# A cross-attention and expert kernel: the spreading of the routes on 128 rows, and the first batch's work in another order on three engines

## The edit

Rows 64 to 127 of `comb_t` and of `pick` are added, so that the spreading matmul has 128 rows in place of 64; GpSimd fills `comb_t` with zeros, by a copy of `warm`, before ScalarE and VectorE write its first 64 rows. In the first batch, ScalarE takes the deviation before the keys, the query before the second deviation, the transposed maxima before the weights of unit 0, and the query of batch 1 before the last group of exponentials. VectorE takes the reciprocal and its two normalised tiles before the copy of `wq_hi`, low xn of batch 0 before the moments of batch 1, and the low query before the maxima. TensorE takes the low part of the shifted scores of groups 0 to 2 ahead of batch 1's transposes.

```diff
@@ -132,8 +132,8 @@
         local_head = sb("local_head", [P, HPG, HD])
         neg_pick = sb("neg_pick", [P, HG, P])
         neg_pick_r = sb("neg_pick_r", [P, HG, P], F32R)
-        pick = sb("pick", [PARTS * EXPERTS, NEAR * P])
-        pick_r = sb("pick_r", [PARTS * EXPERTS, NEAR * P], F32R)
+        pick = sb("pick", [P, NEAR * P])
+        pick_r = sb("pick_r", [P, NEAR * P], F32R)
 
 
         k_hi = sb("k_hi", [P, B * KEYS], F32R)
@@ -181,7 +181,7 @@
         chosen = sb("chosen", [P, B, TPB, EXPERTS])
         ch_sum = sb("ch_sum", [P, B, TPB])
         comb = sb("comb", [P, B, TPB, EXPERTS])
-        comb_t = sb("comb_t", [PARTS * EXPERTS, SEQ], F32R)
+        comb_t = sb("comb_t", [P, SEQ], F32R)
         comb_rows = sb("comb_rows", [EXPERTS, T])
 
 
@@ -252,6 +252,7 @@
         heads_set = sem("heads_set")
         neg_pick_set = sem("neg_pick_set")
         smax_set = sem("smax_set")
+        comb_pad_set = sem("comb_pad_set")
         pads_set = sem("pads_set")
         pick_set = sem("pick_set")
         xb_ready = per_batch("xb_ready")
@@ -534,6 +535,7 @@
             deviation(0, 2, 4, 2)
             for pair in range(10, 13):
                 low_weights(pair)
+            nc.gpsimd.tensor_copy(comb_t[:], warm[:]).then_inc(comb_pad_set, 1)
             step(nc.gpsimd.memset(pick[:], 0.0))
             step(nc.gpsimd.affine_select(out=pick[:], in_=pick[:], compare_op=ALU.not_equal, fill=1.0, base=0,
                                          pattern=[[-2, NEAR], [-1, 2], [0, INTER]], channel_multiplier=1))
@@ -647,21 +649,22 @@
 
             act.wait_ge(eps_set, 1)
             load_table(ACT.Sqrt)
+            deviation(0)
             act.wait_ge(kv_done, 1)
             nc.scalar.activation(k_hi[:], k_ps[:, 0:B * KEYS], ACT.Identity, bias=part("bk")).then_inc(k_hi_ready, 1)
-            deviation(0)
             normalise(0, (2, 3))
             evacuate(row(xn_hi, 0), xn_bank[0][:], xn_t_done[0], 1, xn_hi_ready[0])
+            query(0)
             deviation(1)
-            query(0)
             normalise(1, range(TPB))
             load_table(ACT.Exp)
             evacuate(row(xn_hi, 1), xn_bank[1][:], xn_t_done[1], 1, xn_hi_ready[1])
+            evacuate(row(smax_t, 0), smax_bank[0][:], smax_t_done[0], 1, smax_t_ready[0])
             high_weights(0)
-            evacuate(row(smax_t, 0), smax_bank[0][:], smax_t_done[0], 1, smax_t_ready[0])
-            for g in range(HG):
+            for g in range(HG - 1):
                 exps(0, g)
             query(1)
+            exps(0, HG - 1)
             high_weights(6, 7, 8)
             evacuate(stretch(att_t, 0, 0, 2), att_bank[0][0][:, 0:2 * P], att_t_done[0], 1, att_t_ready[0])
             high_weights(9)
@@ -691,6 +694,7 @@
             silu(4)
             up_out(4)
             high_weights(15, 16)
+            act.wait_ge(comb_pad_set, 1)
             evacuate(comb_t[0:EXPERTS, :], router_bank[0][0:EXPERTS, :], comb_rows_done[0], 1, comb_hi_ready)
             silu(5)
             up_out(5)
@@ -924,25 +928,25 @@
 
             dve.wait_ge(x_in[0], 16)
             moments(x, stats, mv, 0).then_inc(var_ready[0], 1)
+            reciprocal_deviation(0)
+            normalise(0, (0, 1))
             dve.wait_ge(small_in_s[0], 16)
             step(nc.vector.tensor_copy(wq_hi[:], part("wq")))
-            reciprocal_deviation(0)
-            normalise(0, (0, 1))
             dve.wait_ge(k_hi_ready, 1)
             nc.vector.scalar_tensor_tensor(k_lo[:], k_ps[:, 0:B * KEYS], part("bk"), k_hi[:].bitcast(F32),
                                            ALU.add, ALU.subtract).then_inc(kv_read, 1)
             nc.vector.tensor_tensor(wq_lo[:], part("wq"), wq_hi[:].bitcast(F32), ALU.subtract).then_inc(small_hi_ready, 1)
+            low_of(row(xn_lo, 0), row(xn_hi, 0), xn_bank[0][:], xn_hi_ready[0], 1, xn_lo_ready[0])
             dve.wait_ge(x_in[1], 16)
             moments(x, stats, mv, 1).then_inc(var_ready[1], 1)
-            low_of(row(xn_lo, 0), row(xn_hi, 0), xn_bank[0][:], xn_hi_ready[0], 1, xn_lo_ready[0])
             dve.wait_ge(kv_done, 2)
             dve.wait_ge(small_in_s[1], 16)
             nc.vector.tensor_tensor(v_rep[:], v_ps[:, 0:B * P].rearrange("p (b f) -> p b f", b=B),
                                     part("bv").unsqueeze(1).broadcast_to([P, B, P]), ALU.add).then_inc(kv_read, 1)
             reciprocal_deviation(1)
+            query_low(0)
             for t in range(TPB):
                 score_max(0, t)
-            query_low(0)
             low_of(row(xn_lo, 1), row(xn_hi, 1), xn_bank[1][:], xn_hi_ready[1], 1, xn_lo_ready[1])
             step(nc.vector.tensor_copy(gate_hi[:], part("gate")))
             nc.vector.tensor_tensor(gate_lo[:], part("gate"), gate_hi[:].bitcast(F32),
@@ -1243,20 +1247,20 @@
             scores(0, 0)
             scores(0, 1)
             shifted_high(0, 0)
+            shifted_low(0, 0)
+            shifted_high(0, 1)
             scores(0, 2)
-            shifted_high(0, 1)
+            shifted_low(0, 1)
             scores(0, 3)
+            shifted_high(0, 2)
+            shifted_low(0, 2)
             pe.wait_ge(xn_act_ready[1], TPB)
             turn(xn_bank[1], xn, 1, 0, 4).then_inc(xn_t_done[1], 1)
             for t in range(TPB):
                 turn_max(0, t)
             query_high(1)
-            shifted_low(0, 0)
-            shifted_low(0, 1)
             shift(0, 0)
             shift(0, 1)
-            shifted_high(0, 2)
-            shifted_low(0, 2)
             shift(0, 2)
             query_low(1)
             head_sums(0, 0, 0)
```

## What the kernel has to compute

```python
x = x + attention(layernorm(x), ctx, ctx)    # q = xn @ Wq + bq; 16 heads; softmax over 32 keys; @ Wo + bo
yn = layernorm(x)
s = sigmoid(yn @ gate_w.T)
# groups of 4 experts: the 4 best of 8 groups by max(s + bias), then the 6 best experts in them
tw = s[chosen] / sum(s[chosen]) * 2.5
routed = sum(tw[e] * (silu(yn @ Wg[e].T) * (yn @ Wu[e].T)) @ Wd[e].T for e in chosen)
shared = (silu(yn @ Sg.T) * (yn @ Su.T)) @ Sd.T
out = x + routed + shared
```

## Where the time went without the edit

| | us |
|---|---|
| median of 3 executions | 128.98 (128.16 to 131.25) |
| the profiled execution | 128.06 |
| its span | 126.3 |
| TensorE matmuls busy | 114.5 (91%) |
| TensorE weight loads busy | 84.1 |
| VectorE busy | 86.0 (68%) |
| ScalarE busy | 73.4 (58%) |
| GpSimd busy | 84.5 (67%) |

### Its profile

The page is one execution under the profiler, slowest core; times in us unless marked ns, Lnnn a source line. Parts: engine busy times, 40 slices in busy tenths (PEclk is TensorE's granted clock), DMA queues, the critical chain, the costliest instruction groups (busy, mean ns, idle before and its releaser), DMA issues. The chain is left out here.

```text
span 126.3 us, 1755 instructions
## 1 busy us (share of the span) xinstructions
PE 114.5 (91%) x517; PEld 84.1 (67%) x517; DVE 86.0 (68%) x214; ACT 73.4 (58%) x138; POOL 84.5 (67%) x90
## 2 busy tenths in 40 slices
PE   5859998999799999999999989959999899999970
PEld 2334786889477887766758578648777677877730
DVE  0696999984107853478497499997179969779900
ACT  4157857267899469446839935517356664555502
POOL 6768989955049999896444378545758788587520
PEclk9999999999769999999999999999999999999998
DMA  3999400000000000266561000000456656600002
GB/s 105 278 394 429 196 0 0 0 8 0 0 0 0 8 3 0 60 208 201 206 210 49 0 0 8 0 0 21 147 204 193 211 192 212 243 18 0 0 0 83
DMA packets 6009, 12.27 MB, mean 97 GB/s; under 512 B 1072, under 2 KB 1328, under 8 KB 5872
## 3 DMA queue, kind: packets, MB, share of 16 engines
q1 hardware_dynamic: 5856, 12.03, 27.9%
q10 hardware_dynamic: 144, 0.13, 0.3%
HBM read 11.50 MB, written 0.66 MB: 96 GB/s over the span
## 5 line engine op out<-in xcount | busy, mean ns | idle before, releaser
L515 POOL TENSOR_TENSOR q_lo<-h,q_hi 128x512 fp32r<-128x512 f32 x30 | 42.1, 1410 | 22.8 <-ACT q_hi L643 22.7
L626 ACT ACTIVATE act_g<-bank 128x512 f32<-128x512 f32 x34 | 20.3, 597 | 26.9 <-PE bank L1009 23.9
L923 DVE TENSOR_TENSOR h<-routes,raw_w 128x512 f32<-128x512 f32 x27 | 28.2, 1055 | 7.3 <-DMA routes<-route_rows_dram 3.7
L1005 PE MATMUL bank<-yn_hi,w_hi 128*128 128x512 f32 x68 | 29.0, 426 | 0.0
L1009 PE MATMUL bank<-yn_lo,w_hi 128*128 128x512 f32 x68 | 27.4, 403 | 0.0
L1006 PE MATMUL bank<-yn_hi,w_lo 128*128 128x512 f32 x68 | 27.3, 402 | 0.0
L903 DVE TENSOR_TENSOR raw_w<-bank,act_g 128x512 f32<-128x512 f32 x27 | 18.4, 683 | 12.1 <-ACT act_g L626 10.3
L643 ACT ACTIVATE q_hi<-h 128x512 fp32r<-128x512 f32 x30 | 18.8, 626 | 5.2 <-PE bank L1009 3.3
L494 POOL TENSOR_TENSOR w_lo<-raw_w,w_hi 128x384 fp32r<-128x384 f32 (+1 forms) x17 | 17.0, 1019 | 6.7 <-ACT w_hi L619 6.3
L1005 PEld LDWEIGHTS bank<-yn_hi,w_hi 128*128 128x128 f32 x68 | 13.1, 192 | 3.3 <-issue 1.0
L1009 PEld LDWEIGHTS bank<-yn_lo,w_hi 128*128 128x128 f32 x68 | 13.1, 192 | 3.2
(11 more groups left out here) (139 smaller groups left out, 164.1 us busy)
## 6 DMA issues: line engine op xcount, KB each, us to landing
routes<-route_rows_dram SPq DMA_DIRECT2D x54, 128.0 KB, 2.9
raw_w<-weights_dram SPq DMA_DIRECT2D x2, 576.0 KB, 7.3
raw_w<-weights_dram SPq DMA_DIRECT2D x1, 1152.0 KB, 11.9
raw_w<-weights_dram SPq DMA_DIRECT2D x1, 960.0 KB, 9.6
routes<-x_tok_dram SPq DMA_DIRECT2D x2, 256.0 KB, 3.7
small<-small_dram SPq DMA_DIRECT2D x1, 288.0 KB, 5.9
small<-small_dram SPq DMA_DIRECT2D x1, 257.0 KB, 3.2
out_t_dram<-att_t SPq DMA_DIRECT2D x1, 256.0 KB, 3.7
```

What stands on the lines that cost most here:

```text
L515: nc.gpsimd.tensor_tensor(h_lo[i % 2], product_of(n), h_hi[i % 2].bitcast(F32), ALU.subtract).then_inc(h_lo_ready, 1)
L626: nc.scalar.activation(act_g[n % 2][:], gate_bank[n % 2][:], ACT.Silu).then_inc(silu_ready, 1)
L923: nc.vector.tensor_tensor(h[n % H_BUFS][:], route, gu(n), ALU.mult).then_inc(h_ready, 1)
L1005: nc.tensor.matmul(out, lhs_t[0], rhs[0], start=start, stop=False)
```

## Measured

Run time went up by 2.0%.

| | before | after |
|---|---|---|
| median us | 128.70 (128.16 to 131.25, 4 executions) | 130.66 (130.27 to 132.01, 4 executions) |
| ratio, after to before | | 1.0204 (95%: 1.0164 to 1.0244) |
| the profiled execution, us (its span) | 128.06 (126.3) | 130.63 (128.9) |

The change makes the kernel 2.0% slower; whether it is over 2% is open, as the interval has 2% inside.

The account below looks back on a forecast made before the run. It took a chain carried by VectorE to set the pace at batch 0's start, GpSimd to feed the gated products, then TensorE's clock to set the price. Sum: 128.98 - 0.5 + 0.2 - 0.7 = 128.0 us, range 126.2 to 129.6.

Parts of the forecast that it names:

- The front of batch 0: Start of batch 0: the low query fills some 0.5 to 0.7 us of VectorE's idle 1.02 us; 0.5 us won.
- The earlier query of batch 1: ScalarE's high query of batch 1 comes 2 us earlier, but the maxima of batch 1 wait for VectorE all the same.
- The 128 rows: Spreading matmuls on TensorE: full rows may avoid clock losses around the 64-row spreads, saving a median 0.7 us.
- the copy: GpSimd's extra 128x512 pass before its work from 38.4 us: about 1 us, mostly taken up by idle time; 0.2 us charged.
- The stretch at 0.58 in 33 to 36 us: TensorE busy without gaps: at a clock of 0.58 there it loses about 1.6 us, at 1.00 nothing.
- The forecast's sentence on the other side: TensorE at low clock one more stretch, GpSimd's full 1 us on the path: about 130.5 us; over 2% slower 0.04.

## Review

### Why the prediction was wrong

The forecast was 128.0 us, in a range of 126.2 to 129.6 us; measured were 130.66 us, 2.0% slower.

**The main cause** is TensorE's clock in the middle of the attention. The new order brings TensorE's work forward against VectorE's, on which it depends (on ScalarE the query of batch 1 before the last exponentials; on TensorE the low shifted scores before batch 1's transposes). TensorE runs dry before the third scores matmul of batch 1: it idles 1.33 us in one piece, where it was 0.18 us. About 1.6 us later the granted clock is at 0.50, for some 3 us, and the projection and the keys' matmuls that VectorE waits for take about twice as long. With six useless matmuls put into that idle time, and nothing else altered, the kernel took 128.86 us instead of 130.66 us (ratio to the kernel before 1.0014 instead of 1.0204), and the clock stayed at 1.00. From the first maximum of batch 1 to the logits it took 12.06 us, as in the kernel before, and the changed kernel 13.42 us. With the new order and the old 64 rows the kernel took 131.22 us, and 14.73 us for that part.

**The front of batch 0 was to win 0.5 us, by a low query that fills idle time of VectorE.** This is the step that failed: the sum had the idle time filled and no price for what the order does to the others. In the kernel with the new order and the old 64 rows, VectorE was indeed 0.7 us earlier behind the low query and the maxima, counted from x; it then waited 0.96 us for the high xn of batch 1, since TensorE's transposes of batch 1 now stand behind the low shifted scores. At the first maximum of batch 1 it was 0.3 us behind the kernel before, and at the logits, with TensorE's clock at 0.50 in between, 3.0 us.

**The earlier query of batch 1 was to change nothing, as its maxima wait for VectorE.** That is right for VectorE, but the same fact helps to leave TensorE idle. This swap alone, in the kernel before, made TensorE's wait 0.45 us instead of 0.18 us, and the time 129.05 us (ratio 1.0030, 0.9988 to 1.0071): a loss can't be told from none. It takes the rest of the order to make the gap of over 1.3 us; which part of the rest wasn't separated.

**The deviation of batch 1 behind the query was overlooked, and little hangs on it.** In the changed kernel's profile VectorE waited 1.72 us for it, and the maxima began at 13.21 us, not 11.44. But TensorE's early matmuls ran at the low clock there, and so the query came late. In the kernel with the new order and the old rows, where they ran at the high one, VectorE didn't wait, and the maxima began at 11.58 us. In two kernels with the old order at that place and a slow start of the matmuls they began at 13.14 and 12.36 us. So most of these 2 us is a difference between executions and not between the orders. With that swap alone undone the changed kernel took 130.23 us; 0.6% came back at best estimate, with overlapping intervals.

**The 128 rows were to save 0.7 us at the median, by steadier clock, and the copy to cost 0.2 us.** With the rows alone the kernel took 128.19 us, ratio 0.9964 (0.9921 to 1.0006): 0.5 us at best estimate, and not told from none. The profiles are clearer. From the logits to the end of the span it is 92.4 us in all five profiled kernels with 128 rows, and 92.9 to 93.2 us in the three with 64: 0.4 to 0.8 us, near the size forecast. The reason given isn't borne out, as no profile has a fall of the clock around the spreads; what full rows do save is told in the last section. The copy took 0.61 us on GpSimd, not about 1 us, and no loss from it shows.

**The stretch at 0.58 in 33 to 36 us was read rightly as TensorE's loss, but hardly any of it is the kernel's.** The three matmuls of the logits, the six after them and four transposes take TensorE 4.0 us before and 2.5 us after, which is 1.5 us against the 1.6 us of the forecast (the row itself, 0.42 of 3 us, gives 1.3 us). But of the five kernels with 128 rows two have such a stretch behind the logits and three don't, and all take 92.4 us from there to the end. The forecast's sentence on the other side, one more stretch at the low clock, GpSimd's full 1 us on the path and about 130.5 us, has the first half of the mechanism and not the second; that its time fits so well is in part luck. It got a chance of 4% for slower by over 2%, which looks small, though the measured interval doesn't say which side of 2% the truth is on.

**What stays open.** The slow start of TensorE's matmuls around 9 us comes in kernels of either order, each profiled once, and no run shows what decides it. Nor is it shown what in the kernel before makes some executions take over 130 us, as none of these was profiled. With the gap filled, all ten executions were at 127.64 to 129.40 us. In its profile the logits are 1.6 us late, counted from x, all of it ahead of the first maximum of batch 1, against 1.1 us with the 128 rows alone; how often the new order brings the slow start isn't known.

### What to carry to other kernels

When an order is changed so that one engine gets its work earlier, ask at once where it will then stand idle, and for how long in one piece: in this kernel TensorE's gap grew from 0.18 to 1.33 us, and its clock was at 0.50 soon after. Follow each operation moved on one engine to who waits for it on the others, in the order of their queues; a reciprocal ahead of the maxima is only as early as the deviation that feeds it. To test such a loss, fill the gap with matmuls of no use before rearranging anything: here it took one line, left the wait as it was and took the low clock away. And before a time in one profile is put down to a change, see how the same place varies between kernels that don't differ there: counted from x, the start of the maxima varied by 1.5 us at one and the same order.

### What the runs showed of the hardware

**Gaps of 0.45 to 1.5 us were followed by the low clock, but not every such gap was.** Before the third scores matmul of batch 1 TensorE idled 1.33 us (in two kernels), 1.49 and 1.51 us, and each time the clock was at 0.50 within 0.5 to 2 us of the gap's end; in one run that was so with 0.45 us. Against that, the kernel before idles longer at its start and its matmuls then run at full pace:

```profile
7.43 0.74 PE L1014 MATMUL bank<-ident,routes 128*128 128x128 f32 x4 [1.68 <-DVE routes L766]
9.26 0.40 PE L1006 MATMUL bank<-xn_hi,wq_lo 128*128 128x512 f32 x1
9.50 0.39 PE L1220 MATMUL bank<-warm 128*128 128x512 bf16 x1
```

After the same gap of 1.68 us the kernel with the 128 rows alone started these two matmuls 0.43 us apart. And gaps of 0.42 and 0.52 us just ahead of the logits are in all eight profiles: in four the clock fell around them, in four it stayed at 1.00. So the length of one gap doesn't settle it.

**The column of the granted clock and the pace of the matmuls can differ.** The same two matmuls in the kernel with the gap filled, and the stretch that they are in:

```profile
9.16 0.63 PE L1010 MATMUL bank<-xn_hi,wq_lo 128*128 128x512 f32 x1
9.59 0.65 PE L1224 MATMUL bank<-warm 128*128 128x512 bf16 x1
...
9.00:10.00 1.00, 1.00 (x4) 0.44 (x3) 0.96 (x6) 0.00 (x0) 0.00 (x0) 1.00 1.06 444
```

They start 0.43 us apart, while the column says 1.00. It is so in the rows alone and in the query of batch 1 alone, too; in the changed kernel the same spacing stands beside 0.50. It is worth while to hold the column against the starts.

At the low level matmuls of 512 columns start 0.43 us apart (in the changed kernel at 26.72 and 27.15 us), at the high one 0.23 us. The Trainium skill, "TensorE: Matmul & The Clock Gate", in its Part 1, gives two levels, 1.2 and 2.4 GHz, and 426.7 ns from start to start at 512 columns in the lower one; these rows agree.

**A matmul with 64 rows among others with 128 costs more than its slot.** The weight loads of the kernel before, around the second spread:

```profile
51.96 0.19 PEld L1009 LDWEIGHTS bank<-yn_lo,w_hi 128*128 128x128 f32 x1
52.51 0.18 PEld L1198 LDWEIGHTS bank<-comb_t,pick_r 64*128 64x128 f32 x1 [0.37 <-issue]
52.93 0.19 PEld L1005 LDWEIGHTS bank<-yn_hi,w_hi 128*128 128x128 f32 x1 [0.24 <-issue]
```

and of the changed kernel:

```profile
55.44 0.19 PEld L1013 LDWEIGHTS bank<-yn_lo,w_hi 128*128 128x128 f32 x1
55.67 0.19 PEld L1202 LDWEIGHTS bank<-comb_t,pick_r 128*128 128x128 f32 x1
55.90 0.19 PEld L1009 LDWEIGHTS bank<-yn_hi,w_hi 128*128 128x128 f32 x1
```

From the load before the spread to the one after it are 52.93 - 51.96 = 0.97 us with 64 rows and 55.90 - 55.44 = 0.46 us with 128: with 64 rows the spread's weights and the next ones are each loaded only as their own matmul starts (at 52.51 and 52.94 us), with 128 rows a slot ahead of it (the spread's at 55.67 us for 55.90 us). By the starts of the matmuls (52.19, 52.51 and 52.94 us, against two steps of 0.23 us) it is 0.75 - 0.46 = 0.29 us for each spread, or 1.4 us for five, an estimate. Only a part of it reaches the end: from the first spread to the fifth it is 11.28 us with 64 rows and 10.91 us with 128, 0.4 us less. The Trainium skill, "TensorE: Matmul & The Clock Gate", in Part 3, The mechanism, lists that a weight load overlaps a running matmul only when their groups of rows differ, and says ahead of that list that a load into the background weight buffer is pulled ahead as well. The rows of this case agree with the second and not with the first: the loads of 128 rows each start under a matmul that uses the same 128 rows, and those at a change of height are the ones that don't. Which buffer a load goes to no run here shows.
